# Vision tower on one core: dense attention with window-attention work placed by TensorE time, and window attention whose held operand is the values in four column strips

**Profile.** The page is one execution under the profiler, slowest core; times in us unless marked ns, Lnnn a source line. Parts: engine busy times, 40 slices in busy tenths (PEclk is TensorE's granted clock), DMA queues, the critical chain, the costliest instruction groups (busy, mean ns, idle before and its releaser), DMA issues. The chain is left out here.

```text
span 15178.4 us, 277018 instructions
## 1 busy us (share of the span) xinstructions
PE 13022.5 (86%) x106548; PEld 4487.7 (30%) x106722; DVE 6332.0 (42%) x15439; ACT 11346.1 (75%) x14144; POOL 980.1 (6%) x1070
## 2 busy tenths in 40 slices
PE   5689989989998998999899899988776989887778
PEld 3432222323222332323233232321112333332222
DVE  5554443434344343334343333421004455436666
ACT  0078888898888889898988989899994666642222
POOL 1110000000000000000000000000001000000000
PEclk7699999999999999999999999999997898888888
DMA  0000000000000000000000000000000000010000
GB/s 17 14 8 9 10 9 9 5 12 9 8 5 13 7 7 12 8 8 6 13 8 7 12 8 8 7 8 5 1 1 11 16 12 16 12 23 13 13 13 6
DMA packets 519226, 148.13 MB, mean 10 GB/s; under 512 B 513939, under 2 KB 517566, under 8 KB 517974
## 3 DMA queue, kind: packets, MB, share of 16 engines
q1 hardware_dynamic: 492646, 124.36, 3.8%
q10 hardware_dynamic: 25328, 6.43, 0.2%
HBM read 71.92 MB, written 59.04 MB: 9 GB/s over the span
## 5 line engine op out<-in xcount | busy, mean ns | idle before, releaser
L1278 ACT ACTIVATE probs<-ring 128x898 f32<-128x898 f32 (+1 forms) x11200 | 9326.8, 942 | 1038.6 <-PE ring L1229 1013.8
L1213 PE MATMUL acc<-probs,v 128*5 128x449 f32 x44800 | 5353.1, 546 | 753.3 <-ACT probs L1278 678.0
L1229 PE MATMUL ring<-qt,kt 32*128 32x449 bf16 (+1 forms) x22400 | 2259.9, 362 | 155.7 <-ACT probs L1278 147.4
L1229 PEld LDWEIGHTS ring<-qt,kt 32*128 32x128 bf16 (+1 forms) x22400 | 635.9, 91 | 4549.0 <-ACT probs L1278 3733.6
L1908 ACT ACTIVATE ca_probs<-ca_ring 128x1024 f32<-128x1024 f32 (+4 forms) x1744 | 1267.2, 781 | 586.5 <-PE ca_ring L1853 402.1
L1213 PEld LDWEIGHTS acc<-probs,v 128*5 128x5 f32 x44800 | 709.7, 85 | 2175.4 <-issue 2109.5
L2218 ACT ACTIVATE moe_gate<-moe_ps_a 128x512 f32<-128x512 f32 (+1 forms) x616 | 339.9, 552 | 922.3 <-PE moe_ps_w L2179 922.3
L1875 PE MATMUL ca_acc<-ca_probs,ca_v 128*17 128x512 f32 (+4 forms) x6976 | 739.0, 499 | 29.5 <-issue 27.9
L1853 PE MATMUL ca_ring<-ca_qkt 128*128 128x512 bf16 (+4 forms) x3315 | 725.2, 332 | 35.6 <-ACT ca_probs L1908 18.5
L613 POOL TENSOR_TENSOR arena<-arena,hm 128x392 f32<-128x392 f32 x512 | 438.6, 887 | 4354.1 <-DVE arena L708 4311.8
L2178 PE MATMUL moe_ps_a<-moe_f,moe_w_whole 64*128 64x512 f32 (+1 forms) x1232 | 661.6, 618 | 29.5 <-DVE moe_hid L2109 23.5
(11 more groups left out here) (355 smaller groups left out, 12380.9 us busy)
## 6 DMA issues: line engine op xcount, KB each, us to landing
ca_x<-seq SPq DMA_DIRECT2D x16, 800.0 KB, 5.5
w_x<-tokens SPq DMA_DIRECT2D x512, 12.2 KB
tokens<-arena SPq DMA_DIRECT2D x512, 12.2 KB
w_x<-padded SPq DMA_DIRECT2D x512, 12.2 KB
padded<-arena SPq DMA_DIRECT2D x512, 12.2 KB
x<-seq SPq DMA_DIRECT2D x8, 800.0 KB, 5.4
moe_x<-x SPq DMA_DIRECT2D x8, 800.0 KB, 5.4
moe_acc<-base SPq DMA_DIRECT2D x8, 800.0 KB, 5.4
```

Source lines behind the costliest of these rows:

```text
L1213: ins = mm.matmul(acc[32 * h:32 * h + D + 1, 0:WIDTHS[qb]], v[b % 2][0:keys_of(t), t, 4 * hg + h, :], probs[0:keys_of(t), h % 2, 0:WIDTHS[ ...
L1229: ins = mm.matmul(ring[0:keys_of(t), n % RING, h % 2, 0:WIDTHS[qb]], kt[s % 2][rows, t * P:t * P + keys_of(t)], qt[s % 2][rows, qb * WIDE: ...
L1278: sc.activation(pb[n % PROBS][0:keys_of(t), :, 0:width], ring[0:keys_of(t), n % RING, :, 0:width], ACT.Exp).then_inc(exp_done, 1)
```

**Starting point.**

| | before |
|---|---|
| median of three executions | 15184.48 us (15180.42 to 15188.07) |
| profiled execution, its own time | 15180.49 us |
| span of the profiled execution | 15178.4 us |
| TensorE busy, share of the span | 13022.5 us, 86% |
| TensorE weight loads | 4487.7 us, 30% |
| VectorE | 6332.0 us, 42% |
| ScalarE | 11346.1 us, 75% |
| GpSimd | 980.1 us, 6% |

**Task.**

```python
def _swin_block(x, p, shift, rpi, amask):          # C = 64, NH = 8, HD = 8, N = 49
    h = _layernorm(x, p['n1g'], p['n1b']).reshape(B, H, W, C)
    ...
    qkv = (xw @ p['qkv_w'].T + p['qkv_b']).reshape(B_, N, 3, NH, HD).transpose(2, 0, 3, 1, 4)
    attn = jnp.einsum('bhnd,bhmd->bhnm', q * SCALE, k)
    attn = attn + p['rpb'][rpi].transpose(2, 0, 1)[None]
    ...
    attn = jax.nn.softmax(attn, axis=-1)
    o = jnp.einsum('bhnm,bhmd->bhnd', attn, v).transpose(0, 2, 1, 3).reshape(B_, N, C)
    o = o @ p['proj_w'].T + p['proj_b']
    ...
    x = shortcut + h.reshape(B, H * W, C)
    y = _layernorm(x, p['n2g'], p['n2b'])
    y = jax.nn.gelu(y @ p['w1'].T + p['b1'], approximate=False)
    return x + y @ p['w2'].T + p['b2']

def _L0_attn_ref(x, w_qkv, b_qkv, w_proj, b_proj): # the dense stage, H = 16, D = 4
    ...
    attn = jax.nn.softmax(jnp.einsum('bhqd,bhkd->bhqk', q, k), axis=-1)
    out = jnp.einsum('bhqk,bhkd->bhqd', attn, v)
    ...
```

**Modification.**

- The layout of the product of probabilities and values: before, a 128x128 piece of turned probabilities is the held (stationary) operand and 36 columns of values and ones move past; the output is divided by the sum that the ones give, then turned by a transpose (`w_ot`). After, the values of one pair of heads of two windows (128 x 32) are held and the turned probabilities (128 columns) move; four head pairs write four strips of 32 output partitions of one bank. The output is there already turned, and VectorE multiplies it by a constant 0/1 tile `own` that keeps each head's own part. `w_ot`'s unit and the second `w_pv` unit are gone.
- The softmax is normalised before the product, by a new VectorE step `w_norm` (sum, reciprocal, multiplication, for each pair of windows), and the transposes of the probabilities (`w_pt`) wait for it.
- The value projection is two units of one half each instead of one.
- The projection's bias is added to the residual on VectorE in `w_square`, instead of through a row of ones.
- Slots are placed beside the dense steps by a table of TensorE times (`COST`), for the shares of the segments and for the steps inside a segment, and a step takes at most one slot with a TensorE unit.

```diff
-VW = 2 * SD + 2
+VW = 2 * SD
...
-BANKED = ("p_mm", "w_xt", "w_qk", "w_v", "w_sc", "w_pt", "w_pv", "w_ot", "w_pr", "m_xt", "m_up", "m_down", "m_back", "sums", "xt",
+BANKED = ("p_mm", "w_xt", "w_qk", "w_v", "w_sc", "w_pt", "w_pv", "w_pr", "m_xt", "m_up", "m_down", "m_back", "sums", "xt",
...
         if last:
             slots.append([("w_pr", n - 1), ("w_store", n - 1)] + [("w_load", n + 3)] * (r + 3 < ROWS))
-        slots.append([("w_v", n)] + [("w_square", n + 1)] * more)
-        slots += [[("w_sc", n, 0)], [("w_sc", n, 1)], [("w_sc", n, 2), ("w_exp", n, 0)], [("w_sc", n, 3)],
-                  [("w_pt", n, 0), ("w_exp", n, 1)], [("w_pt", n, 1)] + [("w_scale", n + 1)] * more, [("w_pv", n, 0)],
-                  [("w_pt", n, 2)], [("w_pt", n, 3)], [("w_pv", n, 1)]]
-    return slots + [[], [("w_ot", n)], [], [("w_pr", n), ("w_store", n)], []]
+        slots += [[("w_v", n, 0)], [("w_v", n, 1)] + [("w_square", n + 1)] * more]
+        slots += [[("w_sc", n, 0)], [("w_sc", n, 1)], [("w_sc", n, 2), ("w_exp", n, 0)], [("w_sc", n, 3), ("w_norm", n, 0)],
+                  [("w_exp", n, 1), ("w_norm", n, 1)], [("w_pt", n, 0)], [("w_pt", n, 1), ("w_norm", n, 2)], [("w_pt", n, 2), ("w_norm", n, 3)],
+                  [("w_pt", n, 3)] + [("w_scale", n + 1)] * more, [("w_pv", n)]]
+    return slots + [[], [("w_pr", n), ("w_store", n)], []]
 
 
 def mlp_slots(b, layer):
@@ -252,6 +250,16 @@
     return slots
 
 
+COST = {"p_mm": 0.84, "w_xt": 0.55, "w_qk": 1.01, "w_v": 0.6, "w_sc": 0.86, "w_pt": 0.59, "w_pv": 1.0, "w_pr": 1.07,
+        "m_xt": 0.53, "m_up": 0.95, "m_down": 1.65, "m_back": 0.41, "xt": 0.56, "qkv": 0.82, "turn": 0.4, "ot": 0.53, "proj": 0.56}
+QUIET = 0.4
+
+
+def cost(slot):
+
+    return sum(COST[e[0]] for e in slot if e[0] in COST) or QUIET
+
+
 def front_shares():
 
 
@@ -260,11 +268,14 @@
     for b in range(1, B):
         slots = front_slots(b)
         span = [s for s in range(HG * (b - 1) - 1, HG * (b - 1) + HG - 1) if s >= 0]
-        own = [len(beside_slots(s)) for s in span]
-        level = (len(slots) + sum(own)) / len(span)
+        own = [sum(map(cost, beside_slots(s))) for s in span]
+        level = (sum(map(cost, slots)) + sum(own)) / len(span)
         at = 0
         for n, s in enumerate(span):
-            to = len(slots) if n == len(span) - 1 else at + max(round(level - own[n]), 0)
+            to, room = at, level - own[n]
+            while to < len(slots) and (n == len(span) - 1 or room > cost(slots[to]) / 2):
+                room -= cost(slots[to])
+                to += 1
             shares[s] = slots[at:to]
             at = to
     return shares
@@ -287,6 +298,7 @@
             due = (n + 1) * len(one) // total
             mixed.append(one[done] if due > done else two[n - done])
             done = due
+        whole, spent = sum(map(cost, mixed)), 0.0
         at, of, taken = 0, BLOCKS * (TILES - 2), 0
         for qb in range(BLOCKS):
             for t in range(TILES):
@@ -295,8 +307,14 @@
                     events.append(("sums", s * BLOCKS + qb - 1))
                 if t >= 2:
                     at += 1
-                    while taken < at * total // of:
+                    busy = False
+                    while taken < total and (at == of or spent + cost(mixed[taken]) / 2 <= whole * at / of):
+                        banked = any(e[0] in COST for e in mixed[taken])
+                        if banked and busy and at < of:
+                            break
+                        busy = busy or banked
                         events += mixed[taken]
+                        spent += cost(mixed[taken])
                         taken += 1
                 events.append(("weigh", s, qb, t))
         assert taken == total
...
-        wq, wk, wv, wo = (both(n, [P, C]) for n in ("wq", "wk", "wv", "wo"))
+        wq, wk, wv, wo, bo = (both(n, [P, C]) for n in ("wq", "wk", "wv", "wo", "bo"))
+        own = sb("own", [P, P])
...
+        v2 = sb("v2", [P, PAIRS, HP, 2, VW])
         mx = sb("mx", [P, PAIRS, SH])
         pr = sb("pr", [P, PAIRS, SH, SLOT])
-        rden = sb("rden", [P, 8, 2])
+        den = sb("den", [P, PAIRS, SH])
         w_ot = sb("w_ot", [P, PAIRS, P])
 
...
                        (b2[i][:, :], a[f"b2_{i}"].rearrange("o c -> c o"))]
+            tables += [(wo[i][r * VW:(r + 1) * VW, :], a[f"wproj_{i}"][r // 2 * VW:(r // 2 + 1) * VW, :]) for r in range(P // VW)]
+        tables.append((own[:, :], a["own"]))
...
                 def w_square(n):
+                    layer = place(n)[1]
+                    steps.link(vec.tensor_tensor(w_x[n % 4][:, :, :], w_x[n % 4][:, :, :], bo[layer][:, :].unsqueeze(1).to_broadcast([P, PAIRS, C]), ALU.add))
                     squared(w_xs[:, :, :], sq[:, :, :], w_var[:, :], w_var_ready)
 
...
 
-                def w_v(n):
-                    u = number["w_v", n]
+                def w_v(n, i):
+                    u = number["w_v", n, i]
                     dve.wait_ge(side_ready, START + u + 1)
                     for e in range(2):
                         rows = slice(SLOT * e, SLOT * (e + 1))
-                        got = bank(u)[rows, :].rearrange("p (w a two d) -> p (w a) two d", w=8, a=HP, two=2)[:, :, e, :]
-                        ins = vec.tensor_copy(v2[rows, :, :, e * SD:(e + 1) * SD].rearrange("p w a d -> p (w a) d"), got)
+                        got = bank(u)[rows, 0:4 * C].rearrange("p (q w a two d) -> p q w a two d", q=2, w=2, a=HP, two=2)[:, :, :, :, e, :]
+                        ins = vec.tensor_copy(v2[rows, 2 * i:2 * i + 2, :, :, e * SD:(e + 1) * SD].rearrange("p q a w d -> p q w a d"), got)
                     ins.then_inc(side_out, 1)
 
...
 
-                def w_pv(n, i):
-                    u = number["w_pv", n, i]
+                def w_norm(n, p):
+                    at = pr[:, p, :, 0:NW]
+                    dve.wait_ge(w_exp_ready, START + 2 * n + p // 2 + 1)
+                    steps.link(vec.reduce_sum(den[:, p, :], at, AX.X))
+                    steps.link(vec.reciprocal(den[:, p, :], den[:, p, :]))
+                    vec.tensor_tensor(at, at, bcast(den[:, p, :], NW), ALU.mult).then_inc(w_norm_ready, 1)
+
+                def w_pv(n):
+                    u = number["w_pv", n]
                     dve.wait_ge(side_ready, START + u + 1)
-                    got = bank(u)[:, 0:8 * 2 * VW].rearrange("p (n h v) -> p n h v", h=2, v=VW)
-                    own = [(slice(SLOT * h, SLOT * (h + 1)), h) for h in range(2)]
-                    for rows, h in own:
-                        ins = vec.reciprocal(rden[rows, :, :], got[rows, :, h, 2 * SD:VW])
-                    steps.link(ins)
-                    to = on[:, 2 * i:2 * i + 2, :].rearrange("p w (a two d) -> p (w a) two d", two=2, d=SD)
-                    for rows, h in own:
-                        for e in range(2):
-                            ins = vec.tensor_tensor(to[rows, :, e, :], got[rows, :, h, e * SD:(e + 1) * SD], bcast(rden[rows, :, e], SD), ALU.mult)
-                    ins.then_inc(side_out, 1)
-
-                def w_ot_(n):
-                    u = number["w_ot", n]
-                    dve.wait_ge(side_ready, START + u + 1)
-                    vec.tensor_copy(w_ot[0:C, :, :].rearrange("c w t -> c (w t)"), bank(u)[0:C, :]).then_inc(side_out, 1)
+                    vec.tensor_tensor(w_ot[:, :, :], bank(u).rearrange("c (w t) -> c w t", t=P), own[:, :].unsqueeze(1).to_broadcast([P, PAIRS, P]),
+                                      ALU.mult).then_inc(side_out, 1)
 
                 def w_pr(n):
                     u = number["w_pr", n]
...
 
-                def w_v(n):
-                    layer, u = place(n)[1], number["w_v", n]
+                def w_v(n, i):
+                    layer, u = place(n)[1], number["w_v", n, i]
                     pe.wait_ge(side_out, START + max(room(u), out_of("w_xt", n)))
                     pe.sem_inc(taken, 1)
-                    for w in range(8):
+                    for w in range(4 * i, 4 * i + 4):
                         for h in range(2):
-                            ins = mm.matmul(bank(u)[SLOT * h:SLOT * (h + 1), w * C:(w + 1) * C],
+                            ins = mm.matmul(bank(u)[SLOT * h:SLOT * (h + 1), w % 4 * C:(w % 4 + 1) * C],
                                             w_ht[:, w // 2, SLOT * (w % 2):SLOT * (w % 2) + SLOT], wv[layer][:, :], start=True, stop=True)
                     ins.then_inc(side_ready, 1)
 
@@ -1051,34 +1067,26 @@
 
                 def w_pt(n, p):
                     u = number["w_pt", n, p]
-                    pe.wait_ge(w_exp_ready, START + 2 * n + p // 2 + 1)
+                    pe.wait_ge(w_norm_ready, START + PAIRS * n + p + 1)
                     pe.wait_ge(side_out, START + room(u))
                     pe.sem_inc(taken, 1)
                     for h in range(HP):
```

(76 more changed lines are left out.)

**Effect.** The edit saved 0.65% of the run time.

| | before | after |
|---|---|---|
| median | 15182.45 us | 15085.98 us (15074.63 to 15093.41) |
| ratio to before | | 0.9935 (95% interval 0.9918 to 0.9952) |
| span of the profiled execution | 15178.4 us | 15091.3 us |
| TensorE busy | 13022.5 us | 12725.7 us |
| VectorE busy | 6332.0 us | 6731.5 us |

The kernel became faster by 0.65%, about 97 us, where 440 us were forecast.

The account below looks back on a forecast made before the run. The prediction took TensorE's order to set the dense stage's pace, with ScalarE waiting for scores. It summed 380 + 35 + 80 + 20 - 75 = 440 us saved, giving 14745 us, between 14580 and 14930 us.

Parts of the forecast that it names:

- the new layout: Dense stage, 112 window rows: held values replace held probabilities and the turning back goes, saving 3.4 us a row, 380 us.
- the normalisation on VectorE: Dense stage: the transposes now wait for VectorE, in order; 75 us of the gain taken back.
- the placing of slots by TensorE time: Beside the dense attention: placing units by their time evens out steps, a gain of perhaps 80 us.
- a unit fewer a row: Dense stage: one unit fewer for each window row should save about 35 us more.
- the first image: The first image's work, in the open, was to give about 20 us.
- The premise that TensorE's time comes back nearly one for one: Dense stage: TensorE time saved shortens the stage nearly equally while ScalarE waits for scores, 842 us in the large form.
- The load: VectorE beside the dense attention: about 3.1 us more a row, 350 us, on an engine busy 0.41.
- off the path: Dense stage: VectorE's added 350 us does not set the pace; 75 us taken back because transposes wait for it.
- The other side: Dense stage: TensorE stands through all four normalisations, placing gives nothing; 580 us come in against 435 saved, about 15330 us.

**Why the prediction was wrong.**

The prediction said 14745 us, 440 us below the time before, and the kernel took 15085.98 us. Its largest term, the new layout, was right. The main cause of the small gain is the normalisation on VectorE, which the transposes now wait for: it was taken at 75 us and cost about 250 to 290. The other is the placing of slots by TensorE time, taken as a gain of 80 us: it cost 65 to 100. The miss of 340 us falls on the two in parts of similar size: 177 to 213 us on the first and 144 to 180 on the second, by the order in which they are taken out.

**The new layout was forecast well.** It was to give 380 us of TensorE time, 35 us for a unit fewer a row and 20 us in the first image, 435 in all. With the layout alone, that is with the normalisation left out and the slots spread by number, the kernel took 0.9703 of the time before: 451 us. Held values with 32 columns passed at 36 ns a piece where held probabilities took 123. The Trainium skill, page "TensorEngine Tiling (Array Packing)", section "Performance Considerations", names this swap of held and moving operand, with column tiling by four, for a moving side of 32 (here 36: 32 columns of values and 4 of ones). This case's trace gives 123/36 = 3.4. The split was off, so that the total came so near is partly luck: the dense stage gave about 370 us (10627.2 to 10257.5 from first to last exponential) instead of 415, and the first image 94 us (808.8 to 714.4) instead of 20. The premise that TensorE's time comes back nearly one for one failed in the light steps. On average a step without a unit took 1.6 us before and after, about what ScalarE needs for its two exponentials (244 in 200 us, 1.64 us for two). The dropped transposes of the output were 0.63 us a row on TensorE and stood in steps of 1.79 us, so they gave only 0.19 us a row.

**The normalisation was taken at 75 us and cost about 250 to 290.** With the normalisation left out of the kernel after, it ran in 14804.26 us instead of 15085.98. With the slots spread by number instead, leaving it out gave 14749.27 us against 14993.9. Two mechanisms lie in it. The first is the wait: each pair of windows needs 1.32 us of VectorE between the exponentials and the transposes, and for pairs 2 and 3 it also stands behind the 0.69 us copy of the transposes before (their steps went from 1.88 to 2.38 us, those of pairs 0 and 1 from 1.83 to 2.03). With the normalisation still computed but waited for by no transpose, 170 us came back. The second is the plain load, 112 us. The load was forecast rightly: 350 us more on VectorE beside the dense attention, and 348 were measured (3900 to 4248). The step that failed is the next one, that VectorE, busy 0.41, is off the path, so that 75 us are enough for the wait. That share is an average: where the row's transposes stand, VectorE has 2.0 us of work for a step of 1.8 us, and an engine that is idle for half of the millisecond is then the last one. Nor did the prediction count the first image, where no dense step hides the chain: there the normalisation cost 122 us for 16 rows, 7.6 us a row, more than its own 5.3 us, and the first exponential came 33 us later than before instead of 20 us earlier.

**The placing by time was taken as a gain of 80 us and cost 65 to 100.** Put alone into the kernel before it made that 0.51% slower; on top of the layout with its normalisation it cost 0.66%, without the normalisation 0.42%. The term rested on no row: that equal loads on TensorE make equal steps. The traces show what it left at nothing. In the three pairs of kernels that differ in the placing alone, each row below goes from slots by number to slots by time. The first three columns of figures are VectorE's waits for loads (850 to 11300 us), TensorE's waits of over 2 us in the dense stage, and the time of the dense stage in which the granted clock was at the lower of its two levels (1.2 GHz).

| by number, then by time | waits for loads | TensorE's waits over 2 us | at the lower clock | dense stage |
|---|---|---|---|---|
| kernel before | 37, 174 us | 28 (171 us), 55 (307 us) | 348, 567 us | 10627, 10701 us |
| layout and normalisation | 32, 117 us | 28 (170 us), 49 (236 us) | 276, 495 us | 10381, 10483 us |
| layout alone | 22, 105 us | 28 (171 us), 46 (231 us) | 266, 467 us | 10258, 10321 us |

A slot for a load or for VectorE's chain has hardly a cost in the table and passes quickly, so VectorE waits for data that is on its way, TensorE waits for VectorE, and more of the stage passes at the lower clock. Steps that touch such a stretch took 281 us more than steps of the same kind at full clock in the kernel before, and 467 us with the placing alone; 244 and 384 in the second pair, 231 and 360 in the third. Against that stand the steps at full clock: reckoned at their means, all steps of the stage got shorter by 112, 38 and 66 us. So the evening out that the prediction hoped for was there, and the long waits with the lower clock took more than it gave. This is an account of the traces, which doesn't part the waits from the clock. One run tells against waits for loads as the whole cause: with such slots given the weight of a unit, VectorE's waits for loads fell from 117 to 35 us, TensorE's waits of over 2 us to 29 and the time at the lower clock to 344 us, and the kernel took the same time (15098.59 us). The waits and the lower clock gave 115 us back, and the rest of the steps' time grew by 125. The steps with transposes grew by 44 us, as their wait for the normalisation rose from 160 to 191; what else grew, and why, stays open. The places inside a segment by time, without the shares, gave a ratio of 0.9903 against 0.9869 by number, and the shares by time alone 0.9877. So the places cost something by themselves; the shares cost nothing clear of the noise by themselves, but the two together cost more, 0.9935.

**The sum by ratios.** Of 15184 us the layout gives 451, the normalisation takes 252 of it and the placing 100, which leaves the 99 us of the whole change. It must, as each term is the difference of two ratios in a row and the last is that of the kernel after; it shows the sizes and is no check of them. In the other order the placing takes 64 and the normalisation 288. The forecast was 435 and 80 against 75. The part behind the dense stage was 25 us longer, at a granted clock lower by 0.01; the layout alone had that as well (3777 us against 3742), so it is contained in these ratios and doesn't explain the miss.

**The other side** that the prediction named had the right mechanism and the wrong size: it let TensorE stand through all four normalisations of a row, 580 us, with nothing from the placing, and came to 15330 us. The runs show a little under half of the 580, and a loss by the placing, which it left at zero.

**What to carry to other kernels.**

A busy share of 0.41 says nothing on whether an engine can take work in one place: count its work between two neighbouring units of the bottleneck engine against the time of that step, here 2.0 us against 1.8. Work that moves from behind a product to ahead of it becomes a link of the chain, even when it is the same division. And when slots are spaced by a cost, a table of one engine's times says nothing of the loads and of the other engines' chains that the slots stand for: here it brought TensorE's waits of over 2 us from 28 to between 46 and 55. Whether a table with the other engines' times would do better was not tried.

**What the runs showed that was not expected.**

TensorE's time came back unevenly. The heaviest unit was worth most of what it took away: TensorE's time for the product fell by 314 us (442.4 to 128.5), and the steps with it, with those that its second unit left empty, by 271 us. A light one was worth a third: the dropped transposes were 0.63 us of TensorE and 0.19 us of a step. In this loop, where two engines are near full, the value of a microsecond depends on the step that it leaves.

Removing a visible wait need not move the time: with the slots that carry no TensorE work made as heavy as units, VectorE waited 82 us less for loads, and the ratio was 0.9934 instead of 0.9935.

The normalisation's cost in the dense stage is hardly one of the clock. With it and without it the stage passed 495 and 467 us at the lower clock (276 and 266 with the slots by number); it is the placing that moved this time, by about 200 us each time.
